# Reordering the router of batch 0 and the first expert products, with low parts made by GpSimd

### What does this kernel compute?

```python
x = x + xattn(layernorm(x), ctx)          # sigmoid(q k / sqrt(8)) v, then Wo
t = layernorm(x).reshape(-1, 128)         # 1024 tokens
route_prob = softmax(t @ switch_w + switch_b)
routes = argmax(route_prob)
for e in range(8):                        # only the token's own expert counts
    y = gelu(t @ w1[e] + b1[e]) @ w2[e] + b2[e]     # 128 -> 512 -> 128
    out = where(routes == e, y, out)
x = x + out * max(route_prob)
```

### What was edited?

Batch 0: all moments come from PSUM ahead of the copies of the rows, rank(0) stands ahead of attend(1, 1), and the router's sigmoids behind the last attention sigmoid. One scatter instead of two runs ahead of batch 1's powers. The low parts of batch 1 are made by GpSimd between scatters 2, 3 and 4, no longer by VectorE. One warming product fewer stands ahead of rank(1). Among the experts, down(2) comes ahead of the first transpose (tile 4) and down(3) right behind it.

```diff
-EARLY = 2
+EARLY = 1
@@ gpsimd
+            def low_part(i):
+                pool.wait_ge(x1_high_ok, i + 1)
+                at = slice(i * half_s, (i + 1) * half_s)
+                gp.tensor_tensor(x1_part[:, 1, at], x1n[:, CB + 2 * i:CB + 2 * i + 2, :].rearrange("p c d -> p (c d)"),
+                                 x1_part[:, 0, at].bitcast(F32), ALU.subtract).then_inc(x1_low_ok, 1)
+
             pool.wait_ge(rstd2_ok, C // 2)
-            for c in range(EARLY, C):
+            for c in range(EARLY, CB):
+                scatter(c)
+                if c >= CB - 2:
+                    low_part(c - CB + 2)
+            for c in range(CB, C):
                 scatter(c)
@@ vector, choose(b)
+                else:
+                    dve.wait_ge(y_read, 1)
+                    dve.wait_ge(rows_copied, 1)
@@ vector
             stats_of(0, x1_stats_psum)
+            dve.wait_ge(y_ok, CB)
+            x1_stats_psum(2)
+            x1_stats_psum(3).then_inc(pair_read, 1)
+            dve.wait_ge(pair_read, 1)
+            need(x1_moments(2))
+            x1_variance(2)
             take_rows(0)
-            dve.wait_ge(rows_copied, 1)
-            stats_of(2, x1_stats)
             choose(0)
...
                 mark_slots(CB + 2 * i)
-                low_part(i)
                 mark_slots(CB + 2 * i + 1)
@@ scalar
-            act.wait_ge(y_ok, CB)
+            act.wait_ge(pair_read, 1)
             a.copy(rows[:, 2:CB, 0:E + D], att[:, 0:2 * (E + D)].rearrange("p (c n) -> p c n", c=2)).then_inc(rows_copied, 1)
-            for n in range(len(units) // 2 + 2, len(units) - 1):
+            for n in range(len(units) // 2 + 2, len(units)):
                 sigmoid(n)
             router_sigmoids(0)
-            sigmoid(len(units) - 1)
@@ tensor
             rank_base(0)
+            rank(0)
             attend(1, 1)
-            rank(0)
...
-            keep_warm(att[:], 5)
+            keep_warm(att[:], 4)
             rank(1)
...
+                if i >= 1 and i != DIRECT:
+                    down(i - 1)
                 if i == DIRECT - 1:
                     transpose_slots(DIRECT)
-                if i >= 1:
-                    down(i - 1)
-                if i == DIRECT - 1:
+                    down(i)
                     for j in range(1, AHEAD):
                         transpose_slots(DIRECT + j)
```

More of the change, by code:

```diff
@@ L248, in build_program @@
         q_sb_ok = [sem("q_first_ok"), sem("q_second_ok"), sem("q_batch1_ok")]
-        xb_ok, rows_copied = sem("xb_ok"), sem("rows_copied")
+        xb_ok, rows_copied, pair_read = sem("xb_ok"), sem("rows_copied"), sem("pair_read")
         score_ok, prob_ok, att_ok, att_copied = sem("score_ok"), sem("prob_ok"), sem("att_ok"), sem("att_copied")
@@ L457, in take_rows @@
                               ).then_inc(y_read, 1)
-            def x1_stats(n):
-                return v.bn_stats(stats[:, n, :], x1[:, n, :])
             def x1_stats_psum(n):
@@ L539, in store_shift @@
                                        ).then_inc(shift2_ok, 1)
[L541 to L545, removed]
             def mark_slots(n):
```

### What did one profiled run look like?

One profiled execution on the slowest core, in us unless ns is written; L12 is line 12 of the kernel. 1 busy time (PEld: TensorE's weight loads), 2 busy tenths in 40 slices (PEclk: granted clock), 3 DMA queues, 4 the chain that ended last, 5 costly groups with the idle time before them and its releaser, 6 DMA issues.

```text
span 76.9 us, 1544 instructions
## 1 busy us (share of the span) xinstructions
PE 64.6 (84%) x474; PEld 45.6 (59%) x475; DVE 41.6 (54%) x182; ACT 42.5 (55%) x113; POOL 31.9 (41%) x50
## 2 busy tenths in 40 slices
PE   2999999899999989693778995999999999998000
PEld 1288762322741437222155994999999999997000
DVE  0156699533195489859998013667555555434000
ACT  0713559882859973709924776155555555565000
POOL 6607009100033003867378500057878555555810
PEclk9999999999999999999999999999999999999955
DMA  0999999999993000110111119898999983111000
GB/s 0 262 298 296 289 170 291 413 417 402 408 412 141 0 0 0 35 39 29 42 35 42 40 34 252 221 382 276 228 246 380 374 312 133 51 46 53 29 0 0
DMA packets 9193, 13.62 MB, mean 177 GB/s; under 512 B 985, under 2 KB 6620, under 8 KB 9184
## 3 DMA queue, kind: packets, MB, share of 16 engines
q1 hardware_dynamic: 8016, 11.94, 48.8%
q0 software_dynamic: 736, 1.07, 4.4%
q10 hardware_dynamic: 432, 0.50, 1.9%
HBM read 11.42 MB, written 2.54 MB: 181 GB/s over the span
## 4 chain that ended last, share of the span: by engine, by line
PE 65%; DVE 9%; ACT 7%; POOL 7%; issue 6%; POOLq 0%; DVEq 0%
PE allp L1067 18%; PE allp L1078 8%; PE att L1078 8%; PE allp L895 7%; ACT shared L765 5%; PE misc L964 4%; PE att L910 4%; PE misc L1030 3%; POOL slots_dram L333 3%; POOL rows L346 2%; POOL result L354 1%; PE allp L848 1%; PE misc L995 1%; PE allp L835 1%; PE allp L842 1%
## 5 line engine op out<-in xcount | busy, mean ns | idle before, releaser
L825 ACT ACTIVATE shared<-allp,w_sb 128x128 f32<-128x128 f32 x60 | 17.1, 371 | 11.3 <-PE allp L1067 11.3
L354 POOL DMA_INDIRECT result<-shared x15 | 14.6, 975 | 15.2 <-DVE shared L705 7.6
L1067 PE MATMUL allp<-shared,w_sb 128*128 128x128 f32 x120 | 15.8, 276 | 0.4 <-ACT shared L817 0.4
L1067 PEld LDWEIGHTS allp<-shared,w_sb 128*128 128x128 f32 x120 | 14.5, 192 | 0.8 <-ACT shared L817 0.8
L765 ACT ACTIVATE shared<-allp 103x1024 f32<-103x1024 f32 x12 | 11.7, 1022 | 2.8 <-PE allp L895 2.8
L333 POOL DMA_INDIRECT slots_dram<-rows,slot x8 | 8.3, 1040 | 9.9 <-issue 7.6
L1078 PE MATMUL att<-w_sb,shared 128*128 128x128 f32 x64 | 8.5, 275 | 0.0
L1078 PEld LDWEIGHTS att<-w_sb,shared 128*128 128x128 f32 x64 | 7.8, 192 | 0.0
L1078 PE MATMUL allp<-w_sb,shared 128*128 128x128 f32 x56 | 7.4, 275 | 0.0
L895 PE MATMUL allp<-q_sb,kblk 32*103 32x512 f32 (+1 forms) x56 | 6.7, 562 | 0.5 <-ACT shared L765 0.4
L1078 PEld LDWEIGHTS allp<-w_sb,shared 128*128 128x128 f32 x56 | 6.8, 192 | 0.0
(11 more groups left out here) (167 smaller groups left out, 94.5 us busy)
## 6 DMA issues: line engine op xcount, KB each, us to landing
w_sb<-weights SPq DMA_DIRECT2D x4, 1028.0 KB, 12.4
w_sb<-weights SPq DMA_DIRECT2D x7, 514.0 KB, 6.3
slots_dram<-blank SPq DMA_DIRECT2D x1, 990.0 KB, 10.1
shared<-slots_dram SPq DMA_DIRECT2D x1, 528.0 KB, 5.1
b_sb<-b SPq DMA_DIRECT2D x1, 512.0 KB, 15.4
b_sb<-b SPq DMA_DIRECT2D x7, 64.0 KB, 7.8
shared<-slots_dram SPq DMA_DIRECT2D x1, 264.0 KB, 3.1
x_sb<-tokens SPq DMA_DIRECT2D x1, 256.0 KB, 5.4
```

Of the source, the lines that this page charges most:

```text
L354: gp.indirect_dma_start(out, bass.IndirectOffsetOnAxis(ap=srow[:, i, TOK:TOK + 1].bitcast(I32), axis=0), o_sb[:, i, :], None, bounds_check ...
L825: a.activation(hT[:, i % 3, k * P:(k + 1) * P], h_ps[i % 2][:, k * P:(k + 1) * P], ACT.Gelu_apprx_tanh, bias=w_sb[:, i, WB + k:WB + k + 1] ...
L1067: ins = mm(h_ps[i % 2][:, k * P:(k + 1) * P], w_sb[:, i, W1 + k * P:W1 + (k + 1) * P], sxnT[:, i, :], start=True, stop=True)
```

### How fast was the old version?

| | |
|---|---|
| median of 3 runs | 79.37 us (78.84 to 79.83) |
| profiled execution: its own time | 78.79 us |
| profiled execution: its span | 76.9 us |
| busy PE (TensorE, products) | 64.6 us, 84% |
| busy PEld (TensorE, weight loads) | 45.6 us, 59% |
| busy DVE (VectorE) | 41.6 us, 54% |
| busy ACT (ScalarE) | 42.5 us, 55% |
| busy POOL (GpSimd) | 31.9 us, 41% |
| chain that ended last, by engine | PE 65%, DVE 9%, ACT 7%, POOL 7%, issue 6% |

### What was expected?

From about 38 us TensorE sets the end, through tile 4's transpose, which hangs on GpSimd's last scatter, and the work behind it. 0.2 us from GpSimd plus 0.9 from down(2) give 1.1 us off: 78.3 us, range 77.2 to 79.4.

### Did it help?

New time over old: 0.9893, so faster.

The changed kernel takes 78.52 us (median of 20 runs, 77.79 to 79.24), the kernel before 79.28 us (20 runs, 78.82 to 79.93): ratio 0.9893, 95% interval 0.9859 to 0.9926. It is faster by 0.76 us, about 1%. The ratios on record are not exactly the quotients of the medians (0.9904 here); where the two say different things, both are given.

What follows compares the result with a forecast made beforehand.

Steps and rivals of the forecast that it cites:

- Powers near 32.3 us, scatter 2 near 34.4 us: GpSimd, batch 1: with one early scatter the powers end near 32.3 instead of 34.05 us, scatter 2 starts near 34.4 instead of 34.83.
- One low part 0.65 us, and the last scatter 0.2 us earlier: GpSimd: a low part takes 0.65 us, 0.8 with gaps; two fill the 1.48 us slot wait; last scatter ends 0.2 us earlier.
- The low parts cost GpSimd's time alone: Low parts moved to GpSimd were priced only there, at 0.8 us each with gaps, in 1.48 us it had stood waiting.
- TensorE runs without a gap behind the first transpose, so that down(2), moved ahead of it, gives 0.9 us: TensorE, experts: no gap after tile 4's rows arrive, so running down(2), 0.90 us, ahead of its transpose takes 0.9 us off the end.
- The strongest way to the other side: low parts of 1.5 us, and a TensorE clock that falls: GpSimd low parts of 1.5 us beside busy VectorE delay the transpose 1.7 us: 80.0 us; a falling clock makes it some 81.2.
- its two parts: The forecast gain of 1.1 us: 0.2 us from GpSimd's earlier last scatter plus 0.9 us from down(2) ahead of the first transpose.

### Why was the prediction right on the time and wrong on where it came from?

The prediction said 78.3 us, 1.1 us less than before, in a range of 77.2 to 79.4; the kernel takes 78.52 us, 0.76 us less. The main cause of the gain is that GpSimd computes batch 1's powers (the reciprocal standard deviations) earlier, behind one scatter instead of two and after an earlier batch 0: they end at 32.22 instead of 34.04 us, and batch 1's normalised rows and slots follow. With two scatters put back ahead of the powers and all else as changed, the kernel took 79.10 us (ratio 0.9981, 0.9943 to 1.0019, against 0.9893, 0.9859 to 0.9926), no longer to be told from before. The low parts on GpSimd work against it: with them back on VectorE alone it took 77.37 us. So the rest of the change is worth 1.9 us by the medians and 1.6 us by the ratio, and moving the low parts took back 1.1 or 0.8 us of it.

The traces split the gain of the powers. Counted from the first attention sigmoid, which lies ahead of all that was changed, they end 1.98 us earlier: the first scatter of batch 0 starts 0.72 us earlier, and with two scatters put back the powers end 1.27 us later. In time only the scatter was tested by itself; the new order of batch 0 was not, and so its share of the time is not shown. Nor was the warming product that is left out. In the changed kernel TensorE stood 0.35 us for batch 1's choice behind those that stay; they took about 0.27 us each (three in 0.81 us), so by this estimate one more would have found room there. What it does to the granted clock was not tested.

- *Powers near 32.3 us, scatter 2 near 34.4 us.* Right: 32.22 and 34.38 us.
- *One low part 0.65 us, and the last scatter 0.2 us earlier.* Nearly: the low parts took 0.75 and 0.93 us, and the scatter came 0.42 us earlier (0.58 us counted from the first sigmoid). The prediction saw that the low parts fill the time that the earlier powers free on GpSimd, but took that for free, because GpSimd would only have stood there. It would not: with the low parts away its last scatter starts at 40.94 instead of 42.26 us (0.2 us of this is an earlier start of that execution). The 1.48 us of waiting in the kernel before was due to late slots, and the same change makes the slots earlier.
- *The low parts cost GpSimd's time alone.* Left out was what they do to VectorE: beside the first low part one VectorE instruction with two operands in SBUF took 950 instead of 188 ns, on the way to batch 1's slots.
- *TensorE runs without a gap behind the first transpose, so that down(2), moved ahead of it, gives 0.9 us.* This is the step that failed. Put alone into the kernel before, the new order gave 79.19 against 79.27 us (ratio 1.0035, 0.9998 to 1.0071), and 0.42 us between two traces counted from the first sigmoid; with all else changed and the old order kept the kernel took 78.55 us. The transposes ask for rows in three reads, and the third, for tile 7, lands at 50.93 us in the changed kernel. With 0.9 us less work between the two transposes TensorE reached it 0.77 us too early. With that read split in two the time was 77.98 us; with the low parts back on VectorE as well it was 76.93 instead of 77.37 us, and a wait of 0.89 us for tile 7 was gone.
- *The strongest way to the other side: low parts of 1.5 us, and a TensorE clock that falls.* The low parts stayed under 1 us, and the granted clock stayed at 1.00 in the profiled execution from 20 to 70 us. In other executions with the same wait it did fall, without a loss in time that the runs show (last section).

The sum came out because its two parts erred to opposite sides: of the 0.9 us for the new order the run times show nothing and one pair of traces 0.4 us, and the 0.2 us for GpSimd was too little, since with the old order kept the other changes alone gave 0.6 to 0.7 us (ratio 0.9923, 0.9883 to 0.9964). That the number was right was in good part luck.

The chain of the kernel before showed one wait behind 40 us, and the prediction read that as the only one. The row that warned of the second stood in the same timeline: the normalising of tile 7 at 51.16 us, after VectorE waited 0.54 us for the read, and done at 51.50, half a microsecond before TensorE needed it at 52.04. A product moved ahead by 0.9 us could gain no more than that slack.

```profile
51.16 0.34 DVE L668 TENSOR_SCALAR shared<-shared 128x128 f32<-128x128 f32 x1 [0.54 <-DMA shared<-slots_dram]
...
52.04 0.27 PE L1053 MATMUL allp<-wqi,shared 128*128 128x128 f32 x1
```

The Trainium skill, "SBUF — State Buffer", section "Who interferes with whom", states that a VectorE instruction with two inputs in SBUF contends with a GpSimd instruction that reads SBUF, that the pair of ports the two share is an exclusive lock, and that issue order decides who blocks. The trace agrees on the block: the 950 ns instruction has both inputs in SBUF, GpSimd's low part ran from 35.35 to 36.10 us, and the instruction ended at 36.16. On who came first it says less: VectorE's record starts at 35.21 us, ahead of GpSimd's, whose spans are rough. With two early scatters put back the same instruction started inside the low part (at 36.13 us, in 35.66 to 36.45) and took 0.37 us, again until just behind its end.

### What carries over to other kernels?

Idle time of an engine in the old trace is no room for new work if the same change removes the cause of the idling: price the added work against the schedule after the change, here 0.8 to 1.1 us. Before a piece of work is pulled ahead of one wait, look up the slack of the next one on the same engine (here 0.5 us at the third read), because the gain ends there. And work moved from VectorE to GpSimd can still cost VectorE time when both read SBUF at once: here 0.76 us in one instruction. Two single traces are best counted from a common event ahead of the change; here that settled 0.2 to 0.8 us of unequal start.

### What did the runs show of the hardware?

In the profiled executions of two kernels, the one with the old product order and the one with the split read alone, TensorE's granted clock read 0.50 (1.2 GHz) from about 39 to 42 us, after TensorE had waited 1.40 us for the one-hot matrices of batch 1. In the changed kernel it waited there just as long, 1.40 us, and the clock read 1.00 throughout. The windows, of the kernel with the old order (us, busy time of PE, PEld, DVE, ACT, POOL, granted clock, DMA share, GB/s):

```profile
37.00:38.00 1.00, 0.51 (x2) 0.30 (x2) 1.00 (x2) 0.20 (x1) 0.99 (x2) 1.00 0.18 63
...
39.00:40.00 1.00, 1.00 (x4) 0.81 (x3) 0.90 (x7) 0.00 (x0) 0.69 (x2) 0.50 0.20 68
40.00:41.00 1.00, 0.84 (x2) 0.12 (x1) 0.86 (x5) 0.12 (x1) 0.70 (x2) 0.50 0.01 0
```

Its first expert product started at 41.20 instead of 40.58 us, yet TensorE still stood 0.26 us at the transpose of tile 4 and 0.31 us at that of tile 7 for their rows, so the late start set neither. In the kernel with the split read alone the first expert product started at 41.38 us and TensorE ran from there to tile 7 without a stop, so there part of the slower clock at least lay on the path.

It may have touched more runs than these two. Of the changed kernel's 20 runs, 8 had a mean granted clock of 0.954 to 0.962 and 12 one of 0.976 to 0.995; the two profiled executions with the fall had 0.954 and 0.957. The 8 were not slower: their median is 78.12 us, that of the 12 is 78.68 us. None of the 32 runs of the kernel before whose clock is on record lies below 0.975. Why it fell in some executions and not in others is not shown.
